# First nucleus search of a four-layer graph kernel: ScalarE counts three of eleven row tiles, between its takings of the diffusion's results

### What is the reference?

```python
for s in range(STEPS):                      # 2
    A = _adj_from_feats(Xa, W1, W2, W3)     # softmax rows cut to the smallest set with mass 0.9
    Xf = Rf @ Xf                            # Rf, Rb: S scaled by its row sums, column sums
    Xb = Rb @ Xb
    Xa = A @ Xa
    Z = Z + (Xf @ U1[s] + Xb @ U2[s] + Xa @ U3[s])
...
def _adj_from_feats(Xa, W1, W2, W3):
    logits = (Xa @ W1) @ W2 @ (Xa @ W3).T
    # sort, cumulative softmax, keep the entries up to P_NUC = 0.9, softmax of what is kept
```

### Which lines change?

`MINE[0]` goes from 11 (T) to 8: in the first search VectorE counts tiles 0 to 7, and ScalarE tiles 8 to 10, with six passes in each of the seven rounds (Relu and Sign for each tile). VectorE waits for ScalarE's sums at the end of each round and has two small operations more to join them. ScalarE's 50 takings of diffusion results, which stood in a row, are now laid between its passes: `beside_pass` says how many results are taken after each pass, from a table written in advance (`LENGTHS`: 11 us for each of the first six products, 2 us for a product with U, 5.5 us for one with S; 16 us for a round of the search). What is left after the seventh round is taken in a row as before. The semaphores of the shared search are now one pair for each step.

```diff
--- before.py
+++ after.py
@@ -39,7 +39,7 @@
 FAST = (7, 10)
 FLOOR = (1 - P_NUC) * 0.999 / N
 
-MINE = (T, 7)
+MINE = (8, 7)
 
 
 HN = (N + HEADS - 2 + HEADS - 1) // HEADS
@@ -269,7 +269,8 @@
         s_halve, s_cut, s_halve_on, s_cut_on, s_tied = (
             [sem(f"{n}_step{i}") for i in range(STEPS)] for n in ("halve", "cut", "halve_on", "cut_on", "tied"))
         s_cut_known, s_side = sem("cut_known"), sem("side_of_cut")
-        s_span, s_ratio, s_cand, s_excess = sem("span"), sem("ratio"), sem("cand"), sem("excess")
+        s_span, s_ratio = sem("span"), sem("ratio")
+        s_cand, s_excess = ([sem(f"{n}_step{i}") for i in range(STEPS)] for n in ("cand", "excess"))
         s_flags, s_flags_all = sem("flags"), sem("flags_all")
         s_x_final, s_hg = sem("x_final"), sem("hg")
         s_att_hi, s_att_lo = sem("attention_hi"), sem("attention_lo")
@@ -293,6 +294,14 @@
         DIFFUSED = 6 + 4 * T
         L3_LOADS = 16 * (2 + 4 * KD + 5)
 
+
+        LENGTHS = [11.0] * 6 + ([2.0] * T + [5.5] * T) * 2
+        ENDS = [sum(LENGTHS[:n + 1]) for n in range(DIFFUSED)]
+
+        def beside_pass(i, n, m):
+
+            passes = 2 * (T - MINE[0])
+            return sum(end <= 16.0 * (i + (2 * n + m + 1) / passes) for end in ENDS)
 
         KEEP, PART, BOTH = range(3)
         kinds = [KEEP] * 6 + ([BOTH] * T + [PART] * T) * 2 + [KEEP] * T + [BOTH] * T + [PART] * T
@@ -865,18 +874,23 @@
                     nc.scalar.activation(ratios[:, i * T:(i + 1) * T],
                                          ratios[:, (i - 1) * T:i * T] if i else span0, ACT.Sqrt).then_inc(s_ratio, 1)
 
+            def share_pass(s, base, n, m):
+
+                t = MINE[s] + n
+                r = ROWS[t]
+                func, sums = ((ACT.Relu, excess), (ACT.Sign, signs))[m]
+                if n:
+                    act.wait_ge(s_excess[s], base + (2 * n + m - 1))
+                nc.scalar.activation(psum[0:r, 3 * m * BANK:3 * m * BANK + N], rows_b[0:r, t, :], func,
+                                     bias=cand[0:r, t:t + 1], scale=-1.0,
+                                     accum_out=sums[0:r, t:t + 1]).then_inc(s_excess[s], 1)
+
             def share_search(s):
                 with act.Fori(0, FAST[s]) as i:
-                    act.wait_ge(s_cand, i + 1)
-                    base = i * (2 * (T - MINE[s]))
-                    for n, t in enumerate(range(MINE[s], T)):
-                        r = ROWS[t]
-                        for m, (func, sums) in enumerate(((ACT.Relu, excess), (ACT.Sign, signs))):
-                            if n:
-                                act.wait_ge(s_excess, base + (2 * n + m - 1))
-                            nc.scalar.activation(psum[0:r, 3 * m * BANK:3 * m * BANK + N], rows_b[0:r, t, :], func,
-                                                 bias=cand[0:r, t:t + 1], scale=-1.0,
-                                                 accum_out=sums[0:r, t:t + 1]).then_inc(s_excess, 1)
+                    act.wait_ge(s_cand[s], i + 1)
+                    for n in range(T - MINE[s]):
+                        for m in range(2):
+                            share_pass(s, i * (2 * (T - MINE[s])), n, m)
 
             def split_high(u):
 
@@ -903,23 +917,34 @@
             take_qk(0)
             exps(0)
             halved_ratios(0)
-            for kd in range(KD):
-                for c0, cw in CHUNKS:
-                    b = next_step()
+            def take_diffused(n):
+
+                if n == 6:
+                    act.wait_ge(s_inv, 1)
+                    act.wait_ge(s_x_out, 32)
+                b = next_step()
+                if n < 6:
+                    kd, c = divmod(n, len(CHUNKS))
+                    c0, cw = CHUNKS[c]
                     nc.scalar.activation(hT[:, kd, c0:c0 + cw], bank(b, cw), ACT.Copy).then_inc(s_step_taken, 1)
-            act.wait_ge(s_inv, 1)
-            act.wait_ge(s_x_out, 32)
-            for inv in (row_inv, col_inv):
-                for t in range(T):
-                    r = ROWS[t]
-                    b = next_step()
-                    part(bank(b, D, r), inv[0:r, t:t + 1], r)
+                    return
+                product, t = divmod(n - 6, T)
+                inv = (row_inv, col_inv)[product // 2]
+                r = ROWS[t]
+                part(bank(b, D, r), inv[0:r, t:t + 1], r)
+                if product % 2 == 0:
                     nc.scalar.activation(v[0:r, t, :], psum[0:r, b * BANK + D:b * BANK + 2 * D], ACT.Copy,
                                          scale=inv[0:r, t:t + 1]).then_inc(s_step_taken, 1)
-                for t in range(T):
-                    r = ROWS[t]
-                    b = next_step()
-                    part(bank(b, D, r), inv[0:r, t:t + 1], r)
+
+            for i in range(FAST[0]):
+                act.wait_ge(s_cand[0], i + 1)
+                for n in range(T - MINE[0]):
+                    for m in range(2):
+                        share_pass(0, i * 2 * (T - MINE[0]), n, m)
+                        while taken[0] < min(DIFFUSED, beside_pass(i, n, m)):
+                            take_diffused(taken[0])
+            while taken[0] < DIFFUSED:
+                take_diffused(taken[0])
 
             def take_pT(s, t):
                 i = T * s + t
@@ -1191,7 +1216,7 @@
                     nc.vector.tensor_scalar(neg_top[0:r, t:t + 1], top[0:r, t:t + 1], -1.0, None,
                                             ALU.mult).then_inc(s_top, 1)
 
-            def halve(count, first, mine, done):
+            def halve(s, count, first, mine, done):
 
 
 
@@ -1211,7 +1236,7 @@
                         n += 2
                     dve.wait_ge(done, base + n)
                     if mine < T:
-                        dve.sem_inc(s_cand, 1)
+                        dve.sem_inc(s_cand[s], 1)
                     for t in range(mine):
                         r = ROWS[t]
                         if t >= 2:
@@ -1225,7 +1250,7 @@
 
 
                         hers = slice(mine, T)
-                        dve.wait_ge(s_excess, i * (2 * (T - mine)) + 2 * (T - mine))
+                        dve.wait_ge(s_excess[s], i * (2 * (T - mine)) + 2 * (T - mine))
                         nc.vector.scalar_tensor_tensor(out=signs[:, hers], in0=signs[:, hers], scalar=float(N),
                                                        in1=cand[:, hers], op0=ALU.add, op1=ALU.mult).then_inc(done, 1)
                         dve.wait_ge(done, base + (n + 1))
@@ -1289,7 +1314,7 @@
                     hers = slice(MINE[s], T)
                     link(nc.vector.tensor_tensor(target[:, hers], goal[:, hers], total[:, hers], ALU.subtract))
                 dve.wait_ge(s_ratio, sum(FAST[:s + 1]))
-                halve(FAST[s], None, MINE[s], s_halve[s])
+                halve(s, FAST[s], None, MINE[s], s_halve[s])
                 threshold(lambda then: then(nc.vector.scalar_tensor_tensor(
                     out=cand, in0=low, scalar=1 + 2e-5, in1=ratios[:, (FAST[s] - 1) * T:FAST[s] * T],
                     op0=ALU.mult, op1=ALU.mult)), s_cut[s])
@@ -1316,7 +1341,7 @@
 
                     nc.vector.tensor_copy(target, goal).then_inc(s_target[s], 1)
                     dve.wait_ge(s_target[s], 1)
-                    halve(SEARCH - FAST[s], FAST[s], T, s_halve_on[s])
+                    halve(s, SEARCH - FAST[s], FAST[s], T, s_halve_on[s])
                     threshold(lambda then: then(nc.vector.tensor_scalar(
                         cand, low, float(np.exp(SPAN / 2.0 ** SEARCH) * (1 + 2e-6)), None, ALU.mult)), s_cut_on[s])
                 dve.sem_inc(s_cut_known, 1)
```

### What did one profiled run look like?

The page is one execution under the profiler, slowest core; times in us unless marked ns, Lnnn a source line. Parts: engine busy times, 40 slices in busy tenths (PEclk is TensorE's granted clock), DMA queues, the critical chain, the costliest instruction groups (busy, mean ns, idle before and its releaser), DMA issues.

```text
span 1899.1 us, 25037 instructions
## 1 busy us (share of the span) xinstructions
PE 1551.4 (82%) x10087; PEld 1168.0 (62%) x10087; DVE 1186.9 (63%) x1986; ACT 789.5 (42%) x1194; POOL 267.3 (14%) x234
## 2 busy tenths in 40 slices
PE   5979999869940000857999999999999999998998
PEld 5834476757310000746677786968777786866787
DVE  3234999952269998997555646465565646566481
ACT  4733112054457841654444444343434444344220
POOL 0010145256892000231000000000000000000001
PEclk8986999979855555878999999999999999999999
DMA  8200000120100000011351615344361525368000
GB/s 299 88 30 0 1 1 0 44 112 30 45 0 0 0 0 0 0 59 37 67 102 32 113 34 105 57 84 85 60 109 32 104 35 108 61 141 193 4 4 27
DMA packets 267591, 109.30 MB, mean 58 GB/s; under 512 B 248180, under 2 KB 259942, under 8 KB 266712
## 3 DMA queue, kind: packets, MB, share of 16 engines
q1 hardware_dynamic: 267480, 107.74, 25.6%
HBM read 36.33 MB, written 10.11 MB: 24 GB/s over the span
## 4 chain that ended last, share of the span: by engine, by line
PE 62%; issue 16%; DVE 12%; POOL 5%; ACT 3%; DMA 2%; SPq 0%; DVEq 0%; POOLq 0%; ACTq 0%
PE psum L663 26%; PE psum L729 17%; PE psum L522 8%; PE psum L610 3%; PE psum L528 3%; PE psum L586 2%; POOL slot_w L461 2%; DVE slot_u L1336 2%; DMA slot_b<-in_adj 2%; POOL slot_a L463 2%; DVE slot_p L1219 1%; POOL slot_a L462 1%; DVE slot_b L1351 1%; DVE slot_p L1257 1%; DVE slot_p L1301 1%
## 5 line engine op out<-in xcount | busy, mean ns | idle before, releaser
L729 PE MATMUL psum<-slot_h,slot_p 128*128 128x256 f16 (+2 forms) x2904 | 330.5, 272 | 1.3 <-DMA slot_p<-slot_r 1.3
L663 PE MATMUL psum<-slot_k,slot_v 128*128 128x512 f16 (+2 forms) x1584 | 317.9, 355 | 12.7 <-DVE slot_b L1463 6.9
L729 PEld LDWEIGHTS psum<-slot_h,slot_p 128*128 128x128 f16 (+2 forms) x2904 | 286.1, 99 | 36.1 <-DVE slot_x L1472 1.6
L618 PE MATMUL psum<-ident,slot_b 128*128 128x128 f32 (+3 forms) x242 | 37.4, 316 | 269.8 <-DVE slot_b L1351 269.8
L663 PEld LDWEIGHTS psum<-slot_k,slot_v 128*128 128x128 f16 (+1 forms) x1584 | 156.8, 99 | 156.3 <-DVE slot_b L1463 8.2
L1219 DVE SCALAR_TENSOR_TENSOR slot_p<-slot_b,small 128x1354 f32<-128x1354 f32 (+1 forms) x147 | 250.6, 1769 | 1.8 <-DVE small L1204 1.6
L1037 ACT ACTIVATE psum<-psum,small 128x1354 f32<-128x1354 f32 (+1 forms) x88 | 119.9, 1362 | 271.9 <-DVE small L1448 271.9
L618 PEld LDWEIGHTS psum<-ident,slot_b 128*128 128x128 f32 (+3 forms) x242 | 32.3, 165 | 275.8 <-DVE slot_b L1351 274.5
L663 PE MATMUL psum<-slot_t,slot_b 128*128 128x170 f16 x2304 | 175.5, 237 | 2.5 <-DVE slot_t L1415 2.5
L663 PEld LDWEIGHTS psum<-slot_t,slot_b 128*128 128x128 f16 x2304 | 172.9, 97 | 3.2 <-DVE slot_t L1415 2.8
L1444 DVE CUSTOM_DVE_ANT_0 psum<-psum,slot_a 128x1354 f32<-128x1354 f32 (+1 forms) x88 | 138.3, 1571 | 37.3 <-PE psum L663 37.3
(11 more groups left out here) (198 smaller groups left out, 2290.1 us busy)
## 6 DMA issues: line engine op xcount, KB each, us to landing
slot_a<-in_adj SPq DMA_DIRECT2D x1, 6770.0 KB
slot_b<-adj_transposed SPq DMA_DIRECT2D x10, 677.0 KB, 4.9
slot_b<-in_adj SPq DMA_DIRECT2D x2, 2708.0 KB, 15.4
adj_transposed<-slot_a SPq DMA_DIRECT2D x2, 2560.0 KB
slot_w<-in_L_gnn_Wout SPq DMA_DIRECT2D x8, 256.0 KB, 3.3
adj_transposed<-slot_a SPq DMA_DIRECT2D x1, 1650.0 KB
slot_u<-in_L_gnn_U SPq DMA_DIRECT2D x6, 256.0 KB, 6.4
slot_p<-slot_r SPq DMA_TRANSPOSE x88, 3.7
```

The lines of the kernel that those rows point to most:

```text
L618: last = nc.tensor.transpose(bank(3 * (t % 2) + b)[0:ROWS[k], i * P:i * P + ROWS[t]], rows_b[0:ROWS[t], t, k * P:k * P + ROWS[k]], ident[0 ...
L663: last = nc.tensor.matmul(dst, lhs(pl), rhs(pr), start=(first and n == 0 and m == 0), stop=(final and n == len(pieces) - 1 and m == len(PA ...
L729: last = nc.tensor.matmul(dst, pT2[n % 2][0:ROWS[k], part, k, 0:ROWS[i]], vw[0:ROWS[k], other, k, :], start=(part == HI and k == 0 and oth ...
```

### How fast was the old version?

| what | value |
|---|---|
| time, median of 3 | 1901.78 us (1901.36 to 1902.34) |
| profiled execution: its own time, span | 1900.87 us, 1899.1 us |
| TensorE busy | 1551.4 us (82%) |
| VectorE busy | 1186.9 us (63%) |
| ScalarE busy | 789.5 us (42%) |
| GpSimd busy | 267.3 us (14%) |
| chain that ended last: PE / issue / DVE | 62% / 16% / 12% |

### What was predicted before the run?

VectorE's search was taken to bound the 180 to 400 us stage; it ends some 30 us earlier, but the diffusion ends 17 us later, so attention starts at 395, not 392.03: +3 us. Likeliest 1904.8 us, 8 in 10 between 1900 and 1910.

### What happened to the run time?

The kernel now needs 2.1% more time.

The changed kernel takes 1940.74 us, median of 4 runs (1940.35 to 1945.79), the kernel before 1901.85 us in the same comparison: a ratio of 1.0211, with a 95% interval of 1.0193 to 1.0228. The profiled execution has a span of 1938.7 us against 1899.1 us.

The account below looks back on a forecast made before the run.

Parts of the forecast that it names:

- the rounds: First search, VectorE: a round with eight tiles takes 14.3 us instead of 18.51, ending the search some 30 us earlier.
- the table holds TensorE back: Diffusion on TensorE: late takings start product 6 near 241 us, not 228.34; the diffusion ends 17 us later, near 390.5.
- the split into 3 and 1.5: Eleven products with U: 3 us more from the pace of passes and takings, 1.5 from TensorE's clock after the hole.
- from the end of the diffusion to the attention: GpSimd reduces flags some 1.5 us behind its last add, at 392 us; attention starts at 395 instead of 392.03.
- the 18.7 us: Between 180 and 400 us, VectorE's search bounds the stage by 18.7 us over TensorE's diffusion, which ends at 373.30.
- the later stages shift by that: Everything behind the start of the attention moves by its later start: +3 us.
- slow case: Diffusion and search: clock stays low through short products, ScalarE's waits hold VectorE's rounds, 1910 us; no separate chance given.
- GpSimd's masking fits: Adjacency reload lands 17 us later; GpSimd's masking should still fit before its next adds.

### Why the kernel became slower, and where the prediction was wrong

**Main cause.** The changed kernel is 2.1% slower (1940.74 against 1901.85 us) mainly because the masses of ScalarE's three tiles are reckoned in a form that loses exactness, which raises the tie flag of step 0 (it says that some row has equal values at its cut) and so turns on a branch of the attention that did not run there before. VectorE then marks ties on each of the eleven tiles, a scan of 3.0 to 3.7 us and a pass of 1.6 to 2.5 us each, and the attention of step 0 takes 99.2 us instead of 72.6: 26.6 of the 39 us. With the same passes and takings, one small VectorE operation more in a round, and the formula changed to one without cancellation, the scans of step 0 were gone, the attention took 72.1 us and the kernel 1917.3 us. With the padding rows of the last tile kept from raising the flag, the scans stayed and the kernel took 1941.7 us (one run).

**How the sums lose exactness.** ScalarE sums Relu(cand - x) and Sign(cand - x) over a row, and VectorE forms the mass as excess - 0.5 (signs + N) cand: two terms of up to N x cand whose difference is the small mass below the candidate. Evaluating the reference for the inputs of this case in double precision, the cut of step 0 is 0.0074 of the row's total in the median row, so N x cand is 10 times the total there, and a rounding error relative to it enters ten times as large; in step 1 the cut is 0.00049 and the factor 0.66. In the same evaluation no row of step 0 has a tie (28 rows of step 1 have), but two rows of tile 9, which ScalarE counts, pass their goal by only 1.4e-6 and 1.6e-6 of their total. One test that wrongly says "too little mass" leaves the bracket too low; the cut then is below the true one, the sum down to it is at least goal plus cut, and that is the kernel's test for a tie. Which row it was on the chip was not measured, nor whether the error lies in the sums themselves or in goal - total, which the other formula does without. A calculation of the search in single precision for the same inputs (not a run) speaks for the sums: with the cancelling form, added entry by entry, the true cut falls above the bracket in two of ScalarE's rows, also when the totals are exact; with the other form, with exact sums or with sums added in pairs it does so in none. The Trainium skill, "ScalarE activation tables: per-element evaluation and per-set limits", section "What a function is on this engine", says that the accumulator adds fp32 results along the free dimension; no run here shows the accumulator's order or error by itself, only that a formula of the same two passes without the cancelling terms raised no flag.

**Right: the rounds.** The prediction put a round with eight tiles at 14.3 us and the end of the search some 30 us earlier, near 360 us. Measured: 14.29 us, and flags ready 34 us earlier, at 355.2 us.

**Right: the table holds TensorE back.** The prediction said that the table of assumed product times lets ScalarE take results later than TensorE makes them. It put the start of product 6, the first of the eleven with U, near 241 us and the end of the diffusion near 390.5 us, 17 us later than before. Measured: 241.01 and 390.78. For the eleven products with U it added 3 us for the pace of passes and takings and 1.5 us for the clock; they took 24.9 us instead of 20.1, so 4.8 us more. The granted clock was 0.50 of full speed (1.2 GHz) in the 5 us behind the hole of 12.7 us, 0.92 in the next 5 and 1.00 (2.4 GHz) after them. With the table at TensorE's pace there was no such hole, the clock was 1.00, and the eleven products took 23.3 us, which fits the split into 3 and 1.5 (that table also laid the takings otherwise). With the table set to TensorE's pace and nothing else changed, ScalarE took the last result 12.9 us earlier and the kernel 1929.9 us.

**Mis-sized: from the end of the diffusion to the attention.** It let GpSimd reduce the flags some 1.5 us behind the end of the diffusion, at 392 us, and the attention start at 395. The order was right, the term too small: GpSimd's last add ended at 392.08, the reduction started at 402.41 and the attention at 405.23, so the term was 10 us short. Before, the same idle time lay hidden: GpSimd's last add ended at 374.7 us and VectorE's flags came at 389.1, so the row showed only that the reduction follows the flags within 0.1 us. This also means that the 18.7 us between the end of the diffusion and the start of the attention, which the prediction put down to VectorE, were not all there to be won: with the table at TensorE's pace, the search 34 us shorter and the reduction still behind the last add, the attention started at 392.74 us, no earlier than before the change. With the reduction moved behind the fifth of the last eleven adds, the attention started at 391.33, right behind the last taking, and the kernel took 1929.5 us.

**Wrong: "the later stages shift by that".** The prediction moved everything behind the start of the attention by 3 us and gave no term to a change in the attention itself. Its instructions are the same, but whether it marks ties is decided by data, and the data are what the search computes. This step alone missed 26.6 us, and it lay outside every case that the prediction gave. Its slow case (1910 us, a clock that stays low and rounds that wait) did not happen: the clock was back at 1.00 some 10 us behind the hole.

**Right: GpSimd's masking fits.** The prediction let GpSimd mask the reloaded adjacency before its next adds are due. The masking ended at 502.1 us, ahead of the next adds at 509.8.

**The sum.** 13.2 us from the later start and 26.6 from the marking make 39.8 at the end of the attention of step 0, 40.1 at the start of the attention of step 1, and 38.9 in the time. With all three undone (sums without cancellation, early reduction, table at TensorE's pace) the kernel took 1890.3 us, 0.57% below the 1901.0 us of the kernel before in the same comparison: moving three tiles to ScalarE does pay, by 10.7 us, once the start of the attention is set by the diffusion alone and no ties are marked.

### What carries over to other kernels?

Where a kernel branches on data, a change in how a number is computed is a change in which code runs: look for the flags that a sum feeds, see from the trace which branches run today, and form sums from terms no larger than the result. A reduction whose only wait is released late hides its own lead time; before its releaser is made faster, ask how long the engine needs without it, and put the reduction where another wait covers it. A table of times laid in advance holds back whichever engine turns out faster than the table, here by 17.5 us for a pace of 11 us where the first six products took about 8.9 each in the kernel before.

### What did the runs show of the hardware?

- GpSimd stood idle ahead of its partition reduction although nothing that the profile shows held it: 5.6 us in the run with the reduction moved early (no DMA at work; 5.5 us with all three edits), and 9.8 to 10.8 us in the four runs with the reduction behind the last add and a changed search, where the 7.3 MB reload of the adjacency ran beside it (10.3 us and a DMA share of 0.93 in the changed kernel, from 391.0 to 402.4 us). Behind the early reduction another 7.6 us passed before its next add (7.1 us with all three edits). The Trainium skill, "GPSIMD Engine Reference", section 1.1, says that loadable kernel libraries are brought into the cores' instruction memory by DMA at run time. That the gap is such a load is not shown: in the run with the early reduction no queue moved a packet between 363.0 and 369.3 us, so the cause stays open.
- GpSimd's masking was slower where VectorE marked ties beside it: its TENSOR_SCALAR over the adjacency took 2515 ns in the mean, against 2019 in the kernel before and 2044 in the changed kernel with the marking gone. The Trainium skill, "GPSIMD Engine Reference", section 1, says that the two engines share their interfaces to SBUF, with contention for VectorE instructions with two SBUF inputs; the traces agree, as VectorE's counting pass took 1.62 us alone and 2.08 us beside GpSimd's adds.
